# One gather of 2560 bytes per tile in place of five of 512 in the edge index of a graph network

### What is the reference?

```python
src = jnp.concatenate([_s, _d, _loop])
dst = jnp.concatenate([_d, _s, _loop])
_o = jnp.argsort(dst, stable=True)
src = src[_o]
dst = dst[_o]
...
# layer 0: normalised convolution
deg = segment_sum(ones, col)
msg = h[row] * norm[:, None]
agg = segment_sum(msg, col)
...
# layer 1: weights of the edges, gated sum
h_src = h[row]
edge_weights = sigmoid(relu(concat([h_src, h[col]], 1) @ We1 + be1) @ We2 + be2)
aggr = segment_sum(edge_weights * h_src, col)
gate = sigmoid(concat([h, aggr], -1) @ Wg + bg)
h_new = gate * aggr + (1.0 - gate) * h
...
x = layernorm(x + layer0(x, edge_index))
x = layernorm(x + layer1(x, edge_index))
```

### What was edited?

The host lays the table out with five consecutive rows of the old table side by side in each row (2560 bytes), so that row r holds the old rows r to r+4. One indirect DMA per batch fetches 112 such rows in place of five that fetch 112 rows of 512 bytes. VectorE writes one row number per tile and batch in place of five.

```diff
-        row_of = m.sb("row_of", [per, batches, WINDOW_ROWS], I32)
+        row_of = m.sb("row_of", [per, batches], I32)
...
                 for b in range(batches):
-                    for r in range(WINDOW_ROWS):
-                        pool.indirect_dma_start(out=window[:, b, r, :], out_offset=None, in_=ends,
-                                                in_offset=bass.IndirectOffsetOnAxis(ap=row_of[:, b, r:r + 1], axis=0)
-                                                ).then_inc(gathered, 16)
+                    pool.indirect_dma_start(out=window[:, b].rearrange("q r e -> q (r e)"), out_offset=None, in_=ends,
+                                            in_offset=bass.IndirectOffsetOnAxis(ap=row_of[:, b:b + 1], axis=0)
+                                            ).then_inc(gathered, 16)
...
-                for r in range(WINDOW_ROWS):
-                    last = dve.tensor_scalar(row_of[:, :, r], start[:], float(r), None, ALU.add)
-                    chain.mark(last)
-                chain.settle()
+                do(dve.tensor_copy(row_of[:], start[:]))
                 dve.sem_inc(started, 1)
-                dve.wait_ge(gathered, 16 * batches * WINDOW_ROWS)
+                dve.wait_ge(gathered, 16 * batches)
...
-    arrays["ends"] = np.concatenate([np.hstack([lines["dst"].reshape(-1, HALF), lines["src"].reshape(-1, HALF)]), beyond])
+    ends = np.concatenate([np.hstack([lines["dst"].reshape(-1, HALF), lines["src"].reshape(-1, HALF)]), beyond])
+    arrays["ends"] = np.hstack([ends[r:len(ends) - WINDOW_ROWS + r] for r in range(WINDOW_ROWS)])
```

### Where does the old version spend its time?

The page is one execution under the profiler, slowest core; times in us unless marked ns, Lnnn a source line. Parts: engine busy times, 40 slices in busy tenths (PEclk is TensorE's granted clock), DMA queues, the critical chain, the costliest instruction groups (busy, mean ns, idle before and its releaser), DMA issues. The chain is left out here.

```text
span 3867.5 us, 89198 instructions
## 1 busy us (share of the span) xinstructions
PE 3141.1 (81%) x19833; PEld 2378.0 (61%) x19833; DVE 3208.9 (83%) x10124; ACT 2567.1 (66%) x5605; POOL 2448.0 (63%) x2399
## 2 busy tenths in 40 slices
PE   0011112999999995999999998999999999999993
PEld 0011111666666664888888886777777777777772
DVE  3877774777777777888888883799999999999997
ACT  0025665566665553888888885477887878878777
POOL 2014444777777773787878785566666666667662
PEclk9999999999999996999999998999999999999996
DMA  2037776777777774888888885567777777777773
GB/s 59 4 109 258 261 260 217 216 231 232 233 233 221 216 219 162 300 300 297 298 298 298 297 298 202 181 210 228 233 229 233 234 227 234 227 232 233 228 231 115
DMA packets 492578, 869.36 MB, mean 225 GB/s; under 512 B 71082, under 2 KB 99256, under 8 KB 492364
## 3 DMA queue, kind: packets, MB, share of 16 engines
q1 hardware_dynamic: 452124, 813.78, 64.5%
q0 software_dynamic: 38752, 53.67, 5.7%
q10 hardware_dynamic: 1600, 0.80, 0.1%
HBM read 584.09 MB, written 309.39 MB: 231 GB/s over the span
## 5 line engine op out<-in xcount | busy, mean ns | idle before, releaser
L1870 POOL DMA_INDIRECT att_rows<-h,att_slot_src x588 | 700.9, 1192 | 217.4 <-issue 145.8
L1110 POOL DMA_INDIRECT conv_rows<-messages,conv_slot_src x588 | 616.7, 1049 | 201.6 <-issue 174.3
L1879 POOL TENSOR_TENSOR att_scaled<-att_n1n,k_g_row 128x512 f32<-128x512 f32 x196 | 250.7, 1279 | 290.8 <-ACT att_n1n L1998 277.2
L795 POOL TENSOR_SCALAR msg_y_out<-msg_x_in,msg_inverse,msg_offset 128x128 f32<-128x128 f32 x196 | 162.6, 842 | 374.9 <-DVE msg_offset L757 374.9
L1197 ACT ACTIVATE conv_own_x<-conv_y_in,k_roots 128x128 f32<-128x128 f32 x784 | 250.3, 390 | 184.6 <-DMA conv_y_in<-messages 183.8
L1998 ACT ACTIVATE att_n1n<-att_n,att_small,att_guess 128x128 f32<-128x128 f32 x784 | 339.6, 484 | 2.5 <-DVE att_small L2173 2.5
L2011 ACT ACTIVATE att_out_sb<-att_n,att_small,att_guess 128x128 f32<-128x128 f32 x784 | 338.7, 486 | 1.2 <-DVE att_small L2173 1.1
L811 PE MATMUL msg_edges<-msg_ones,msg_hot 96*128 96x1 bf16 x588 | 46.9, 172 | 325.5 <-DVE msg_hot L738 325.5
L1473 POOL TENSOR_SCALAR emb_x_out<-emb_mixed,emb_small 128x128 f32<-128x128 f32 x392 | 222.3, 575 | 136.1 <-DVE emb_small L1437 136.1
L1482 POOL TENSOR_TENSOR emb_x_biased<-emb_x_out,k_bt_row 128x512 f32<-128x512 f32 x196 | 249.1, 1271 | 72.7 <-DVE emb_x_out L1446 71.3
L1032 DVE TENSOR_TENSOR conv_hot<-c_lane,k_slot_rel 128x384 f32<-128x384 f32 x196 | 109.4, 558 | 205.3 <-PE conv_sum_ps L212 205.3
(11 more groups left out here) (219 smaller groups left out, 10062.9 us busy)
## 6 DMA issues: line engine op xcount, KB each, us to landing
msg_x_in<-in_x SPq DMA_DIRECT2D x49, 1024.0 KB
messages<-msg_y_out SPq DMA_DIRECT2D x49, 1024.0 KB, 5.1
conv_y_in<-messages SPq DMA_DIRECT2D x196, 256.0 KB
conv_scale_in<-scale_rows SPq DMA_DIRECT2D x196, 256.0 KB, 3.7
outT<-conv_o_out SPq DMA_DIRECT2D x196, 256.0 KB, 3.9
emb_x_in<-in_x SPq DMA_DIRECT2D x196, 256.0 KB
emb_o_in<-outT SPq DMA_DIRECT2D x196, 256.0 KB, 2.9
x<-emb_x_biased SPq DMA_DIRECT2D x196, 256.0 KB
```

The costliest lines, as they stand in the source:

```text
L1110: pool.indirect_dma_start(out=rows[:, s.slot, t, :], out_offset=None, in_=y, in_offset=bass.IndirectOffsetOnAxis(ap=slot_src[:, s.slot, t: ...
L1870: pool.indirect_dma_start(out=rows[:, s.slot, c, :], out_offset=None, in_=h, in_offset=bass.IndirectOffsetOnAxis(ap=slot_src[:, at:at + 1] ...
L1879: pool.tensor_tensor(scaled[:, b], n1n[:, b], k["g2_row"][:].unsqueeze(1).to_broadcast([P, TILES, D]), ALU.mult).then_inc(scaled_ready, 1)
```

### How fast was the old version?

| what | value |
|---|---|
| time, median of three | 3853.81 us (3848.01 to 3854.15) |
| profiled execution: time, span | 3869.26 us, 3867.5 us |
| DVE busy over the span | 3208.9 us (83%) |
| PE busy over the span | 3141.1 us (81%) |
| POOL busy over the span | 2448.0 us (63%) |
| window gathers in the index (L368 POOL) | 35, 32.9 us busy, 939 ns mean |
| share of the software queue q0 over the span | 38752 packets, 53.67 MB, 5.7% |

### What was expected?

VectorE's 45.2 us wait for 35 gathers, issued one behind the other, was taken as the only path. 34.6 + 0.3 - 1.0 = 33.9 us off 3853.8 us gives 3819.9 us, taken as 3819 us, range 3811 to 3829 us.

### Faster or slower?

The kernel now needs 0.85% less time.

The changed kernel takes 3821.08 us, median of five executions (3815.31 to 3832.85), against 3853.81 us before (3848.01 to 3865.39, five executions). The ratio is 0.9915 with a 95% interval of 0.9890 to 0.9939, so 32.7 us less by the medians. The profiled execution after took 3815.31 us, with a span of 3813.6 us; it was the fastest of the five, and the profiled one of before, with 3869.26 us, lay above all five executions timed there.

The account below looks back on a forecast made before the run.

Parts of the forecast that it names:

- The gathers lie on the only path: VectorE's 45.2 us wait for GpSimd's 35 gathers: a microsecond taken out of it should come out of the kernel's end.
- Cost by the number of gathers, not by bytes: Window gathers on GpSimd: if issue cost goes by row numbers, 28 periods of 1.237 us go, 34.6 us.
- The way to end slower that the forecast feared: Wide gathers cut into 512-byte pieces, 6.2 us each plus 1.6 us landing: 55 against 45 us, kernel 3864 us; slower: chance 0.02.
- The row numbers: VectorE's index arithmetic: five additions in 0.46 us become one conversion of about 0.17 us, 0.3 us more saved.
- The longer end: After the last gather: its data, 57 KB before, is five times as much, about 1 us later.
- The sum: Whole kernel: 34.6 + 0.3 - 1.0 = 33.9 us saved, 3853.8 us becoming 3819.9 us.
- The centre: Whole kernel's forecast time: 3819 us in place of 3819.9 us, as one earlier time lay 6 us under the median.

### Why was the prediction right?

The forecast was 3819 us, with a range of 3811 to 3829 us; measured were 3821.08 us. That the time came within 2 us is in part luck, as the interval of the ratio is 19 us wide; the trace is the sharper witness, and it bears out the mechanism, with one term of the sum 0.2 us too small.

**The main cause.** VectorE stands still until the last window has landed, and GpSimd issues gathers at one every 1.237 us, whatever they carry up to 2560 bytes a row. The change takes 28 of the 35 away, and VectorE's wait falls from 45.2 us to 11.8 us. With 28 idle gathers of 512 bytes put back behind the 7 wide ones and waited for, the kernel was as slow as before (ratio 0.9987, interval 0.9964 to 1.0011) and the wait was 45.2 us; with the same 28 issued but not waited for, the ratio was 0.9914 (0.9881 to 0.9947) and the wait 11.9 us. With the new table alone, read by 35 gathers in pieces of 512 bytes, the ratio was 0.9978 (0.9948 to 1.0007) and the wait 45.1 us.

**The gathers lie on the only path.** The forecast took it that a microsecond out of VectorE's wait comes out of the end, as no other engine had work beside it. It held: the index wait shrank by 33.4 us and the next stage's first load was issued 34.2 us earlier.

**Cost by the number of gathers, not by bytes.** The forecast took 28 periods of 1.237 us, 34.6 us. Measured, from the first gather's start to the last one's end, 43.22 us became 8.59 us, 34.63 us less. With 14 gathers of 1280 bytes the wait was 19.4 us, which seven more periods and an end shorter by 1.02 us give. This is the Trainium skill's advice, in *DMA: Bandwidth & Descriptors*, section "Rules for kernel authors", to coalesce many small transfers into a large one; the trace agrees, with 0.93 us of GpSimd and 0.30 us of issue for 57 KB and for 287 KB. The way to end slower that the forecast feared, a wide gather cut into pieces of 512 bytes at five old periods, 6.2 us, did not come: each took 0.93 us, and its data went in 64 packets of some 4.5 KB.

**The row numbers.** One conversion of 0.17 us in place of five additions in 0.46 us: 0.29 us, forecast 0.3 us. The rows that the forecast names for the 0.17 us have the 0.46 us only, so its size was an estimate there.

**The longer end.** The forecast took 1.0 us for the last gather's larger data. It was 1.23 us: from 1.63 us to 2.86 us after the last gather's end. The traces put it into the transfer: after the last gather's end data moved for another 2.5 us (to about 71.2 us) in the changed kernel, and for another 1.3 us (to about 105.1 us) before. The DMA side is no longer idle in this stage: its share rose from 0.18 to 0.75, at 223 GB/s, and one gather's 287 KB in one period of 1.237 us is 232 GB/s. Whether the last gather's data also stood behind that of the one before it was not tried. The Trainium skill, in *DMA: Bandwidth & Descriptors*, section "Anatomy of one DMA", gives a transfer 2.0 us and its bytes at 436 GB/s; an estimate by it is 2.1 us for 57 KB and 2.7 us for 287 KB, 0.5 us apart. From the last gather's start to VectorE's cast the traces show 2.56 us and 3.79 us, 1.23 us apart, and the measurement decides.

**The sum.** Forecast 33.9 us off the median; by the trace the cast starts 33.91 us earlier (105.47 to 71.56 us), of which 0.2 us is an index that began so much earlier in that execution. The terms as measured give 34.63 + 0.29 - 1.23 = 33.69 us. By the medians it is 32.7 us, and the interval of the ratio (23.5 to 42.4 us) holds all of them. The centre was put 1 us lower than the sum, because one execution before lay 6 us under the others; the 3821.08 us gave no sign of that.

**What nearly misled.** The two profiles differ by 53.9 us. Only 34.2 us of that lies in front of the messages stage; 18.9 us lies in the convolution, which does the same work and in which GpSimd was busy 21.6 us less (595.6 against 617.3 us). The medians leave no room for all of it. In a later session two kernels with the same wait of 45 us, one with the wide table read in 512-byte pieces and one with 28 extra gathers waited for, had convolutions of 852.2 and 840.5 us, and the unchanged kernel's times alone ran from 3847.49 to 3894.62 us. So this part is read as the spread of executions and not as the change's; no profile of the same kernel taken twice shows it directly.

### What carries over to other kernels?

Where one engine waits for a row of indirect gathers, count the gathers and read their period in the timeline. If the DMA share beside them is low (0.18 here), neighbouring rows laid side by side let one gather do the work of several, for the price of a larger table prepared by the host. At 0.75 of the DMA engines little of that is left: the next doubling of bytes for each gather would be paid in transfer time (an estimate: it would ask for 464 GB/s at this period, and the full share comes to some 297 GB/s from 223 GB/s at 0.75). And two profiles are compared stage by stage before their spans are subtracted, since a stage that the change doesn't touch differed by 18.9 us here.

### What did the runs show of the hardware beyond that?

In the kernel with 28 extra gathers of 512 bytes that VectorE does not wait for, these gathers ran under VectorE's work and took longer: the first of the 28 started at 69.24 us and the last at 116.68 us, 47.4 us, against 33.4 us (69.00 to 102.41 us) in the kernel in which VectorE stood idle and waited for them.

Nine of them began while an instruction of VectorE with two inputs ran, and took 2.1 to 2.9 us in place of 0.93 us. One that began at 81.14 us, while such an instruction ran until 82.43 us, ended at 83.24 us; the next began at 83.54 us, the VectorE instruction beside it ended at 84.95 us, and the gather ended at 85.76 us. Eight of the nine ended 0.80 or 0.81 us after the instruction that was running when they began. The ninth (86.06 us, 2.89 us long) ended 1.47 us after it, and 0.10 us after a TENSOR_SCALAR that had begun in between.

Two inputs are not the whole of it. A gather that began at 89.26 us, beside a TENSOR_SCALAR with one input that ran until 90.09 us, took 1.62 us and ended 0.79 us after it, and one that began at 107.41 us, 0.08 us ahead of a TENSOR_SCALAR of 1.33 us, took 1.53 us. The two gathers that began well inside a TENSOR_REDUCE with one input (at 101.25 and 106.17 us) kept their 0.93 us, and so did one that began at 102.49 us, 0.08 us ahead of a two-input instruction, and those beside the casts, MAX8 and MATCH_REPLACE8 (0.93 to 0.94 us). So it seems that GpSimd waits for the end of certain VectorE instructions before it does its work; that reading rests on these times alone.

The Trainium skill, in *SBUF — State Buffer*, section "Who interferes with whom", says that VectorE with two inputs in SBUF contends with a GpSimd instruction that reads SBUF, and that the later one blocks; the gathers delayed by two-input instructions, which read their row numbers from SBUF, and the undelayed one beside the reduce agree with that. What held the gathers beside a one-input TENSOR_SCALAR stays open here. VectorE lost nothing: its two-input instructions took 2.49 us with and without gathers beside them, and from the first of them to the MAX8 it took 31.66 us both with these gathers and in the changed kernel.
